# Summing the routed rows of an expert layer in two sets of memory regions

## What was changed

`sums` gets two sets of two regions. Duos 0, 2, 4, 6, 8, 10, 12 scatter into set one, the other nine into set two; a scatter waits only for the one before it in its own set. `ey` has four buffers, so a scaling waits for the scatter of four duos before. When set one is complete it is read into `passed` (four stages of 2 x 512 columns; seven tiles of the routing now share that memory), and VectorE adds it to x1 in 16 sums. Set two is then read into `routed` as before. Six transfers instead of three clear `sums`, during the attention.

```diff
-CLEARINGS = 2 * REGION // (ZERO_ROWS * P)
+SETS = 2
+SET_ROWS = 2 * REGION
+CLEARINGS = SETS * SET_ROWS // (ZERO_ROWS * P)
+FIRST_SET = range(0, DUOS - 3, 2)
+SET_OF = [0 if n in FIRST_SET else 1 for n in range(DUOS)]
+PLACE = [SET_OF[:n].count(SET_OF[n]) for n in range(DUOS)]
+EY_RING = 4
+STAGES = 4
...
-        ey = [sb(f"ey{i}", [P, D]) for i in range(2)]
+        ey = [sb(f"ey{i}", [P, D]) for i in range(EY_RING)]
...
# sync engine, after the last load of weights
-            sp.wait_ge(summed, 16 * DUOS)
+            sp.wait_ge(summed[0], 16 * len(FIRST_SET))
+            for k in range(COUPLES):
+                rows, _ = couple(k)
+                await_(sp, based, 2 * (k - STAGES + 1))
+                for r in range(2):
+                    first = r * REGION + rows.start
+                    sp.dma_start(passed[:, k % STAGES, r, :].rearrange("p (t d) -> p t d", d=D),
+                                 by_tile(sums[first:first + 2 * P, :])).then_inc(staged[k % STAGES], 16)
+            sp.wait_ge(summed[1], 16 * (DUOS - len(FIRST_SET)))
             for k in range(COUPLES):
                 rows, tiles = couple(k)
                 for r in range(2):
-                    first = r * REGION + rows.start
+                    first = SET_ROWS + r * REGION + rows.start
...
# scale_rows, on ScalarE and in the same way on VectorE
-                await_(act, summed, 16 * (n - 1))
+                if n >= EY_RING:
+                    act.wait_ge(summed[SET_OF[n - EY_RING]], 16 * (PLACE[n - EY_RING] + 1))
...
# VectorE: rows of set two lie SET_ROWS further on
-            nc.vector.tensor_scalar(add_row[:], row[:], region_of, None, ALU.add).then_inc(rows_done, 1)
+            in_first, after = slice(0, 2 * len(FIRST_SET), 2), slice(2 * len(FIRST_SET), DUOS)
+            nc.vector.tensor_scalar(add_row[:, in_first], row[:, in_first], region_of, None, ALU.add)
+            nc.vector.tensor_scalar(add_row[:, 1:2 * len(FIRST_SET):2], row[:, 1:2 * len(FIRST_SET):2], region_of,
+                                    float(SET_ROWS), ALU.add, ALU.add)
+            nc.vector.tensor_scalar(add_row[:, after], row[:, after], region_of, float(SET_ROWS), ALU.add,
+                                    ALU.add).then_inc(rows_done, 1)
...
# VectorE, after the last duo slot
+            for k in range(COUPLES):
+                _, tiles = couple(k)
+                dve.wait_ge(staged[k % STAGES], 32 * (k // STAGES + 1))
+                for r in range(2):
+                    base = x1[:, tiles, :].rearrange("p t d -> p (t d)")
+                    if r:
+                        dve.wait_ge(based, 2 * k + r)
+                    nc.vector.tensor_tensor(base, base, passed[:, k % STAGES, r, :], ALU.add).then_inc(based, 1)
...
# GpSimd, the scatter of duo n
-                if n:
-                    pool.wait_ge(summed, 16 * n)
+                if PLACE[n]:
+                    pool.wait_ge(summed[SET_OF[n]], 16 * PLACE[n])
                 nc.gpsimd.indirect_dma_start(out=sums, out_offset=bass.IndirectOffsetOnAxis(add_row[:, n:n + 1], 0),
-                                             in_=ey[n % 2][:], in_offset=None, compute_op=ALU.add).then_inc(summed, 16)
+                                             in_=ey[n % EY_RING][:], in_offset=None,
+                                             compute_op=ALU.add).then_inc(summed[SET_OF[n]], 16)
...
# GpSimd, the final sums
             for k in range(COUPLES):
                 _, tiles = couple(k)
+                pool.wait_ge(based, 2 * (k + 1))
                 pool.wait_ge(sums_in[k], 32)
```

More of the change, by code:

```diff
@@ L130, in layer @@
         group_max, group_kept = [sb(n, [P, TILES, GROUPS]) for n in ("group_max", "group_kept")]
-        masked = sb("masked", [P, TILES, E])
+        passed = sb("passed", [P, STAGES, 2, 2 * D])
+        masked, expd, over, same, upto, picked, key = [
+            passed[:, i // 2, i % 2, :].rearrange("p (t e) -> p t e", e=E) for i in range(7)]
         top = sb("top", [P, TILES, 8])
-        expd = sb("expd", [P, TILES, E])
-        over, same, upto = [sb(n, [P, TILES, E]) for n in ("over", "same", "upto")]
         n_over, total, inv_total = [sb(n, [P, TILES]) for n in ("n_over", "total", "inv_total")]
-        picked = sb("picked", [P, TILES, E])
         weight = sb("weight", [P, TILES, E])
-        key = sb("key", [P, TILES, E])
         left = [sb(f"left{i}", [P, S]) for i in range(2)]
@@ L160, in layer @@
         table = nc.dram_tensor("table", (T, XW), F32, kind="Internal").ap()
-        sums = nc.dram_tensor("sums", (2 * REGION, D), F32, kind="Internal").ap()
+        sums = nc.dram_tensor("sums", (SETS * SET_ROWS, D), F32, kind="Internal").ap()
         ps_s = [bank(f"ps_s{i}") for i in range(2)]
@@ L211, in layer @@
         eh_turned, ehT_done, e_down, e_scaled0, e_scaled1 = sem("eh_turned"), sem("ehT_done"), sem("e_down"), sem("e_scaled0"), sem("e_scaled1")
-        summed = sem("summed")
+        summed = [sem(f"summed{i}") for i in range(SETS)]
+        staged = [sem(f"staged{i}") for i in range(STAGES)]
+        based = sem("based")
         sums_in = [sem(f"sums_in{k}") for k in range(COUPLES)]
@@ L275, in _ @@
             sp.wait_ge(zeroed, 1)
-            for r in range(0, 2 * REGION, ZERO_ROWS * P):
+            for r in range(0, SETS * SET_ROWS, ZERO_ROWS * P):
                 sp.dma_start(sums[r:r + ZERO_ROWS * P, :].rearrange("(p a) d -> p (a d)", a=ZERO_ROWS),
@@ L819, in scale_rows @@
                 act.wait_ge(e_down, n + 1)
-                await_(act, summed, 16 * (n - 1))
+                if n >= EY_RING:
+                    act.wait_ge(summed[SET_OF[n - EY_RING]], 16 * (PLACE[n - EY_RING] + 1))
                 col = D + 2 * n + 1
-                nc.scalar.activation(ey[n % 2][ROWS:P, :], ps_y[n % 2][ROWS:P, 0:D], ACT.Copy,
+                nc.scalar.activation(ey[n % EY_RING][ROWS:P, :], ps_y[n % 2][ROWS:P, 0:D], ACT.Copy,
                                      scale=xg[n % TOKENS_RING][ROWS:P, col:col + 1]).then_inc(e_scaled1, 1)
@@ L1178, in scale_rows @@
                 dve.wait_ge(e_down, n + 1)
-                await_(dve, summed, 16 * (n - 1))
+                if n >= EY_RING:
+                    dve.wait_ge(summed[SET_OF[n - EY_RING]], 16 * (PLACE[n - EY_RING] + 1))
                 col = D + 2 * n
-                nc.vector.tensor_scalar(ey[n % 2][0:ROWS, :], ps_y[n % 2][0:ROWS, 0:D],
+                nc.vector.tensor_scalar(ey[n % EY_RING][0:ROWS, :], ps_y[n % 2][0:ROWS, 0:D],
                                         xg[n % TOKENS_RING][0:ROWS, col:col + 1], None, ALU.mult).then_inc(e_scaled0, 1)
```

## The program it belongs to

```python
x = layernorm(x + attention(x))                     # x1: T = 2048 rows of D = 256
# mixture of experts: E = 32, I = 176, K = 6 picked of 3 of 8 groups, capacity C = 48 rows an expert
topk_w, topk_idx = jax.lax.top_k(probs, K)
topk_w = topk_w * 16.0
pos = ...                                           # place of the row in its expert's list
slot = jnp.where(pos < C, flat_e * C + pos, E * C)  # rows beyond the capacity are dropped
xb = zeros.at[slot].set(x[tok_idx])[:E * C].reshape(E, C, D)
g, u = jnp.split(jnp.einsum('ech,ehf->ecf', xb, w_gate_up), 2, axis=-1)
yb = jnp.einsum('eci,eih->ech', silu(g) * u, w_down)
out = jnp.einsum('tk,tkh->th', topk_w, yb_of_each_pick)
gs, us = jnp.split(x @ ws_gate_up, 2, axis=-1)      # the shared expert
out = out + silu(gs) * us @ ws_down
x = layernorm(x + out)
```

## Where the time went without the edit

| what | before |
|---|---|
| time, median of 3 runs | 1119.9 us (1117.96 to 1120.22) |
| the profiled execution: span, first to last instruction | 1115.3 us |
| busy of that span: TensorE, VectorE, ScalarE, GpSimd | 990.5, 895.8, 608.8, 574.0 us |
| mean granted clock of TensorE | 0.962 of full speed |
| software DMA queue (gathers and scatters) | 3072 packets, 4.46 MB |
| hardware DMA queue | 20240 packets, 43.37 MB |

### Profiler output for the unedited kernel

The page is one execution under the profiler, slowest core; times in us unless marked ns, Lnnn a source line. Parts: engine busy times, 40 slices in busy tenths (PEclk is TensorE's granted clock), DMA queues, the critical chain, the costliest instruction groups (busy, mean ns, idle before and its releaser), DMA issues.

```text
span 1115.3 us, 15845 instructions
## 1 busy us (share of the span) xinstructions
PE 990.5 (89%) x5260; PEld 787.4 (71%) x5260; DVE 895.8 (80%) x1645; ACT 608.8 (55%) x1166; POOL 574.0 (51%) x274
## 2 busy tenths in 40 slices
PE   3899999999999999999999999999999989798650
PEld 2677787788778887887788878877888768664330
DVE  4899888988898889888988898889888868831215
ACT  3555666566656665666566656665666555221213
POOL 4466556555656555655655565556555510162533
PEclk9999999999999999999999999999999998898875
DMA  5041000000000000000000000000000008048527
GB/s 206 1 172 41 11 1 10 19 9 0 10 19 9 0 9 19 9 0 9 19 9 0 9 19 9 0 9 0 0 0 0 1 27 283 10 136 229 154 29 229
DMA packets 23341, 48.18 MB, mean 43 GB/s; under 512 B 4113, under 2 KB 14353, under 8 KB 22801
## 3 DMA queue, kind: packets, MB, share of 16 engines
q1 hardware_dynamic: 20240, 43.37, 11.8%
q0 software_dynamic: 3072, 4.46, 2.2%
HBM read 36.94 MB, written 10.88 MB: 43 GB/s over the span
## 4 chain that ended last, share of the span: by engine, by line
PE 49%; DVE 31%; DMA 8%; ACT 5%; issue 5%; POOL 1%; SPq 0%; ACTq 0%; DVEq 0%; POOLq 0%
DVE prob L869 11%; PE ps_s L385 11%; PE ps_t L395 8%; PE ps_qk L335 8%; DMA sums<-ey,add_row 7%; PE ps_o L406 7%; PE ps_vy L352 7%; PE ps_vy L374 7%; DVE pT_lo L873 4%; DVE v_lo L873 4%; DVE neg_max L860 3%; ACT v_hi L695 3%; DVE inv_sum L865 1%; POOL xg L1309 1%; DMA acc<-in_xT 1%
## 5 line engine op out<-in xcount | busy, mean ns | idle before, releaser
L1235 POOL TENSOR_TENSOR qk_rot<-qk_rot,rope 128x1024 f32<-128x1024 f32 x62 | 150.5, 2427 | 244.9 <-ACT qk_rot L689 244.9
L669 ACT ACTIVATE prob<-ps_s,neg_max 128x512 f32<-128x512 f32 x256 | 177.3, 693 | 134.1 <-DVE neg_max L860 133.4
L869 DVE TENSOR_SCALAR prob<-prob,inv_sum 128x512 f32<-128x512 f32 x256 | 224.4, 877 | 0.1
L680 ACT CAST pT_hi<-ps_t 128x512 fp32r<-128x512 f32 x256 | 150.8, 589 | 86.0 <-PE ps_t L395 44.8
L1231 POOL TENSOR_TENSOR qk_lo<-qk_rot,qk_hi 128x1024 fp32r<-128x1024 f32 x62 | 149.9, 2417 | 79.3 <-DVE qk_hi L891 79.3
L873 DVE TENSOR_TENSOR pT_lo<-ps_t,pT_hi 128x512 fp32r<-128x512 f32 x256 | 174.2, 681 | 13.7 <-ACT pT_hi L680 13.4
L860 DVE TENSOR_REDUCE neg_max<-ps_s 128x1 f32<-128x512 f32 x256 | 174.9, 684 | 11.7 <-PE ps_s L385 11.6
L395 PE MATMUL ps_t<-consts,prob 128*128 128x128 f32 x1024 | 156.8, 276 | 22.4 <-DVE prob L869 21.4
L395 PEld LDWEIGHTS ps_t<-consts,prob 128*128 128x128 f32 x1024 | 120.3, 140 | 68.2 <-DVE prob L869 43.8
L1237 POOL TENSOR_TENSOR qk_rot<-qk_rot,qk_cos 128x1024 f32<-128x1024 f32 x62 | 149.2, 2406 | 4.9
L406 PE MATMUL ps_o<-pT_hi,v_lo 128*128 128x512 f32 x256 | 113.6, 444 | 11.4 <-DVE pT_lo L873 11.1
(11 more groups left out here) (200 smaller groups left out, 2038.5 us busy)
## 6 DMA issues: line engine op xcount, KB each, us to landing
wgu<-in_wgu SPq DMA_DIRECT2D x12, 704.0 KB
wd<-in_wd SPq DMA_DIRECT2D x16, 352.0 KB
sums<-x SPq DMA_DIRECT2D x3, 1408.0 KB, 9.8
wqk_raw<-in_wqk SPq DMA_DIRECT2D x8, 512.0 KB, 3.3
routed<-sums SPq DMA_DIRECT2D x16, 256.0 KB, 5.9
acc<-in_wgu SPq DMA_DIRECT2D x4, 704.0 KB
acc<-in_xT SPq DMA_DIRECT2D x4, 512.0 KB, 10.5
wv_raw<-in_wv SPq DMA_DIRECT2D x8, 256.0 KB, 2.6
```

Source lines behind the costliest of these rows:

```text
L669: nc.scalar.activation(prob[n % 2][:, i, :], ps_s[i % 2][:], ACT.Exp, bias=neg_max[:, n % 2, i:i + 1], accum_out=row_sum[:, n % 2, i:i + 1 ...
L680: nc.scalar.copy(pT[j % 2][0][:], ps_t[j % 2][:]).then_inc(pT_hi, 1)
L869: nc.vector.tensor_scalar(prob[n % 2][:, i, :], prob[n % 2][:, i, :], inv_sum[:, n % 2, i:i + 1], None, ALU.mult).then_inc(normed, 1)
L1235: nc.gpsimd.tensor_tensor(qk_rot[:], qk_rot[:], rope[:, 1], ALU.mult).then_inc(qk_sined, 1)
```

## Measured

The edit saved 1.2% of the run time.

| | before | after |
|---|---|---|
| time, median | 1118.93 us (1116.58 to 1120.22, 4 runs) | 1103.87 us (1099.16 to 1108.64, 4 runs) |
| the profiled execution: own time, span | span 1115.3 us | 1103.98 us, span 1102.1 us |
| software DMA queue | 3072 packets, 4.46 MB | 3072 packets, 4.46 MB |
| hardware DMA queue | 20240 packets, 43.37 MB | 25024 packets, 51.89 MB |

By the medians the change makes the kernel 15.1 us faster. The ratio of the runs is 0.9877, with a 95% interval of 0.9842 to 0.9913, which is 10 to 18 us. The hardware queue's added 8.5 MB are the three further clearings and the 16 reads of set one.

The account below looks back on a forecast made before the run. The prediction took one serial chain of scatters to bound the experts' stretch. 22 us won and 1 lost took 1119.9 to 1099 us, lowered to 1097 for the clock; range 1086 to 1110 us, 0.93 chance of faster.

Parts of the forecast that it names:

- a serial chain of scatters sets the pace: From the first scatter on: scatters into `sums`, each waiting for the one before, hold 48.1% of the waits from 945 us.
- the scalings into `ey` stand in that chain: In the experts' stretch, from the first scatter on: the two scalings into `ey` stand between the serial scatters.
- TensorE's work is what is left underneath: From 988 us: TensorE needs about 63 us at full clock; 70 us taken, last scaling moves from 1079.94 to about 1058 us.
- One reading behind this: From 1040 to 1060 us before: TensorE mostly waited for links at clock 0.72, so a denser TensorE should get more.
- The prediction's way to be slower: Under weight loads, scatters sharing one queue gain nothing; 4 MB of reads push the end some 10 us: about 1128 us; slower 0.04.
- the end grows by 1 us only: Last scaling to first `routed` sum, 13.4 us before: VectorE's 16 sums, about 12 us, and set two's read add 1 us.
- The 2 us that the prediction took off for the clock: Whole kernel: the clock may give some more, so the forecast was lowered from 1099 to 1097 us.

## Looking back

### Why the prediction was right, and 7 us too hopeful

Forecast: 1097 us (1086 to 1110), faster, from 1119.9 us. Measured: 1103.87 us from 1118.93 us. The main cause of the gain is that the scatters run as two chains: with the two sets and only two `ey` buffers the kernel took 1105.65 us (ratio to the kernel before 0.9873, 0.9822 to 0.9925), with the four buffers and one set 1117.82 us (ratio 0.9994, 0.9973 to 1.0015).

**That a serial chain of scatters sets the pace: right.** From scatter 0 to scatter 8, beside the weight loads, 57.2 us became 40.8 us. That is 16.4 us, more than the whole gain.

**That the scalings into `ey` stand in that chain: wrong.** The chain of waits put a 0.48 us scaling between two scatters, and the prediction took it as a link. But the next scatter starts 0.75 to 0.80 us after the landing with or without it: with four buffers and one set it was 0.76 us between the last two scatters, when all scalings had long been done, and the time of that kernel didn't move. A landing releases GpSimd and ScalarE at once, and the scaling runs in the shadow of GpSimd's own start. In the chain of the kernel before:

```profile
1009.74 0.48 ACT ey L822
1010.45 8.53 DMA sums<-ey,add_row
```

The first row scales duo 3, which the scatter below it, that of duo 2, doesn't need. The program's waits say so: the scaling of duo n waits for the scatter of duo n - 2.

**That TensorE's work is what is left underneath, about 70 us from 988 us to the last scaling: right.** The last scaling was forecast at 1058 us and came at 1060.7 us; counted from the first gather, which lay 2.6 us later in that execution, it came 21.8 us earlier than before, against 22 forecast. That the two agree to 0.2 us is luck, since this stretch varied by 6 us between kernels that hardly differ there (below). The mechanism is not luck: from 988 to 1062 us TensorE was busy 67.16 of 74 us at a mean granted clock of 0.95, which is an estimated 64 us at full clock (67.16 x 0.95), where the prediction worked out 63. Its multiplications by the down weights of duo 0 and of duo 8 start 33.8 us apart in the kernel after, and 33.7 to 33.8 us apart in each of the other four kernels with two sets; before it was 42.7 us, and with four buffers and one set 40.1 us. TensorE in the kernel after:

```profile
994.70 1.09 PE L652 MATMUL ps_vy<-wd,ehT 88*64 88x256 f32 x8
...
1028.47 1.09 PE L652 MATMUL ps_vy<-wd,ehT 88*64 88x256 f32 x8
```

One reading behind this was loose: from 1040 to 1060 us before, TensorE did not mostly wait, it was busy 12.29 of the 20 us. Its clock there did rise, from 0.72 to 0.83.

What the forecast left out is that the scatters, two chains as they are, are slower than this. From scatter 0 to scatter 8 they took 40.8 us, so they fell behind TensorE: scatter 0 started 2.4 us after its duo's multiplication did, scatter 8 9.4 us after. In GpSimd's waits of the kernel after, from 990 to 1062 us, the scatters wait for a scatter before them (first row) as well as for scalings:

```profile
POOL sums L1360 <- DMA sums<-ey,add_row: 15.4, 6, 4.1
POOL sums L1360 <- DVE ey L1203: 14.2, 5, 4.2
```

So beside the weight loads overlap did not double the pace: a scatter started every 5.1 us (40.8 / 8) against 7.2 us (57.2 / 8) before. The DMA summary of 1000 to 1040 us in the kernel after (queue, kind: packets, MB, share of 16 engines; then the issue, with the median us to landing):

```profile
q1 hardware_dynamic: 2000, 8.92, 74.6%
q0 software_dynamic: 1450, 2.07, 25.7%
...
sums<-ey,add_row POOLq DMA_INDIRECT x8, 9.2
```

74.6% and 25.7% together are all of the engines, and with two in flight a scatter took 9.2 us to land (median), where one at a time took 5.3 us (median from 994 to 1052 us before, 4.1 to 9.0 us in the chain). The Trainium skill's "DMA: Bandwidth & Descriptors" (Queues, rings and completion order) says that a DMA engine goes round its queues packet by packet. By that a second scatter behind the first in the same software queue would get no larger turn; the 9.2 us agree with it, but no run here varied the queues or thinned the loads, so this cause is not shown. The prediction's way to be slower, two scatters that share a queue so that a pair takes as long as two links did, with 10 us more for the added reads (its 1128 us is rather 1130 by that sum), is thus real in part: it took back much of the overlap. But TensorE ran ahead of the scatters meanwhile, and up to 1038 us it did not wait for them.

It paid once. In GpSimd's program a shared-expert step (`sh_lo`) stands behind a scatter that waited 3.18 us for its set; the step's inputs had been there since 1036.6 us. TensorE then waited 3.24 us for it and came back at the lower of its two clock levels: granted 0.50 of full speed (1.2 of 2.4 GHz) from 1045.6 to 1049.5 us, with matmuls of 256 columns at 0.41 us that took 0.28 us at 1053 us. GpSimd, TensorE, and the stretch, of the kernel after:

```profile
1042.67 1.57 POOL L1360 DMA_INDIRECT sums<-ey,add_row  x1 [3.18 <-DMA sums<-ey,add_row]
1043.70 1.83 POOL L1262 TENSOR_TENSOR sh_lo<-sh_up,sh_hi 96x512 fp32r<-96x512 f32 x1
```

```profile
1045.59 0.58 PE L574 MATMUL ps_qk<-wsd_hi,sh_lo 128*128 128x256 f32 x1 [3.24 <-POOL sh_lo L1262]
```

```profile
1045.60:1049.50 3.90, 3.90 (x18) 3.90 (x18) 0.00 (x0) 0.00 (x0) 2.22 (x2) 0.50 0.31 51
```

**That the end grows by 1 us only: the step that failed.** The tail, from the last scaling to the first `routed` sum, grew by 6.9 us, from 13.4 to 20.3 us. The prediction saw VectorE's 16 sums in this gap, which fit into it (they end at 1076.8 us, ahead of the first set-two sum on GpSimd at 1079.7 us), and did not follow the scatters past the last scaling. With four buffers no scaling waits for the last scatters: duos 13, 14 and 15 are scaled by 1061.2 us. But all three are in set two and scatter one after the other until 1076.0 us, and only then is set two read:

```profile
1058.40 12.60 SPq L321 DMA_DIRECT2D passed<-sums  x16
1076.03 8.60 SPq L328 DMA_DIRECT2D routed<-sums  x16
```

Here SyncE issues the 16 reads of set one from 1058.40 us, beside those scatters, and the reads of set two from 1076.03 us. With set one neither read nor added, the three scatters took 3.85, 3.75 and 3.87 us in place of 5.22, 5.59 and 4.07, and the tail was 16.9 us: 3.4 us of the 6.9 are this stretch, by the reads or by the sums that go with them, which no run took apart. The reads are the likelier: while the three scatters ran, the DMA engines' busy share was 0.97 with them (1060 to 1076 us) and 0.30 without (1054 to 1066 us). The other 3.5 us are one more link behind the last scaling: duos 13, 14 and 15 land after it, where before only 14 and 15 did. With duo 14 also taken out of set two, the tail was 12.3 us, shorter than before. With duo 14 alone taken out it was 17.9 us: the two links left behind were stretched to 5.89 and 6.57 us, and VectorE's sums ended only 1.5 us before the first `routed` sum. That the added sums cost nothing holds only while the scatters are longer.

So the sum by the terms as measured, from the first gather on: 21.8 us won to the last scaling, 6.9 us given back, 0.8 us won behind it, 15.8 us before rounding; the medians say 15.1. The 2 us that the prediction took off for the clock did not come on top of its 22 us.

**What stays open.** The stretch from the first gather to the last scaling took 76.1 to 82.5 us in kernels with two sets and four buffers, which hardly differ up to there (80.6 in the kernel after; 82.5 with duo 14 taken out of set two, 76.2 with set one unread, 76.1 with both). It went with TensorE's mean granted clock from 1035 to 1057 us: 1.00 in the two fastest, 0.84 and 0.69, mixes of its two levels, in the other two. TensorE's waits in that stretch differed too: 3.2 us for `sh_lo` in the kernel after, 1.1, 1.1 and none in the others. What decided whether the clock fell wasn't tried, and for this reason the times of the runs with duo 14 out (1098.90 us) and with set one unread (1098.85 us) aren't used as the price of what they left out; their tails are.

### What to carry to other kernels

Splitting a serial chain in two wins what the links overlap, which beside full DMA engines was 29% of the stretch (16.4 of 57.2 us) and not half; look at how full the DMA engines are before halving, and at what the producer needs, since it may be ahead of the chain by then. Follow each chain to its end: links that are left when the producer is done lie bare, so leave few of them in the last chain, and price the extra reads that run beside them. Spreading the last scatters over both sets would be one way; it was not tried here, and it would hold back the read of the first set. And before calling an instruction a link because the chain of waits names it, read from the program what the next step waits for.

### What the runs showed of the hardware

A scatter of 128 rows that accumulates took 3.75 to 3.87 us with no reads or loads beside it (set one unread), 5.2 to 6.6 us beside the reads of set one, 256 KB each (the kernel after, and with duo 14 out of set two), 4.1 to 9.0 us beside weight loads with no second scatter in flight (the kernel before), and 8.4 to 10.3 us beside weight loads with a second one (the kernel after, the four in its chain). The next scatter that waits for it starts 0.75 to 0.80 us after it lands.

The 2.6 us at the start of the profiled execution come from 65 us, where both programs do the same work. VectorE scales a probability tile while GpSimd adds two tiles (65.6 to 67.9 us before) and then clears `x1` (67.9 to 70.6 us). VectorE's instruction and the next in the kernel before and in the kernel after:

```profile
65.61 2.61 DVE L869 TENSOR_SCALAR prob<-prob,inv_sum 128x512 f32<-128x512 f32 x1
68.14 3.02 DVE L891 CAST qk_hi<-qk_rot 128x1024 fp32r<-128x1024 f32 x1
```

```profile
65.56 5.00 DVE L885 TENSOR_SCALAR prob<-prob,inv_sum 128x512 f32<-128x512 f32 x1
70.48 0.67 DVE L907 CAST qk_hi<-qk_rot 128x1024 fp32r<-128x1024 f32 x1
```

The same instruction took 2.61 us and 5.00 us (0.88 us on average): in one it got in between GpSimd's two instructions and the next, the cast, was caught; in the other it was caught by both. TensorE then waited 3.6 us for the tile in place of 1.3, and from 70 to 75 us had a mean granted clock of 0.66 (a mix of its two levels) in place of 1.00. The instruction starts before the first clearing of `sums` is issued (70.3 us), and two other kernels that clear both sets there, those with duo 14 out of set two and with set one unread, show the short form (2.62 and 2.61 us) and first gathers at 976.4 and 977.9 us, so the change doesn't force it. But the long form came in three of the five kernels with two sets and in neither of the two with one, one execution each, and what decides between the two wasn't tried. The Trainium skill's "SBUF — State Buffer" (Who interferes with whom) says that VectorE and GpSimd share a port pair as an exclusive lock, and that the order of issue decides who blocks; these rows agree.
